# Giving each expert's first tile a fixed place: the hand-over between the attention stage and the expert stage

## The chip, the cores and the metric

One core of a Trainium2 chip. The metric is the device time of one execution in microseconds (us), median of several. Engines: PE (TensorE, matmuls; PEld is its weight load), DVE (VectorE), ACT (ScalarE), POOL (GpSimd), SP (SyncE, which here only issues DMAs). All run in parallel, each in its own program order, and meet at semaphores.

## The reference

One decoder layer on 64 sequences of 64 tokens of 128 features, so 4096 tokens.

```python
x = _layernorm(x + attn(x))            # banded self attention, no softmax
x = _layernorm(x + xattn(x, ctx))      # 16 heads, top 10% of the keys kept, softmax
aff = x @ centroids.T                  # 8 experts
eid = argmax(aff);  alpha = sigmoid(sum(x * centroids[eid]))
xln = layer_norm(x) * ln_g[eid] + ln_b[eid]
ffn = relu(xln @ w1[eid] + b1[eid]) @ w2[eid] + b2[eid]   # 128 -> 512 -> 128, of the token's own expert
out = _layernorm(x + alpha * ffn)
```

## The kernel before, in words

**Stage one** (attention and routing) takes 256 tokens at a time, 16 pairs of 128-token units, through a software pipeline of seven stages; turn i works on pair i in its first stage, pair i-1 in its second, and so on. The last stage, in turn i, scatters the rows of pair i-6: POOL issues one indirect DMA per unit (L481) that writes each token's row (128 features, gate, token number, mean, reciprocal deviation) into the DRAM tensor `slots`. There each of the 8 experts owns a region of 4224 rows, and a token goes to the next free row of its expert's region; `filled` holds the next free row of each. Semaphore `scattered` counts the landed scatters.

**The hand-over.** When the last pair is routed, DVE writes `pad_row` (L897), and SP and ACT each write 128 padding rows behind the last token of four regions (`pad_regions`, L297 to L301: a register load of the row, then a DMA), so that a partly filled tile ends in rows with a token number that no store accepts. Meanwhile DVE works out the table of tiles (L898 to L930), one small operation after the other, each waiting for the one before it (`listed`): 40 tiles of 128 rows at most, expert by expert, the unused ones pointing to a region of padding. PE brings the table from partitions into one row (L1214). DVE packs it into `row_code` (where a pair of tiles lies) and `round_code` (which experts it has); `table_done` counts these two.

**Stage two** (experts) takes the tiles by pairs, 20 of them, through a pipeline of four stages (`expert_turn` on each engine, 23 turns): *scale* (normalise, transpose, scale; ACT copies the expert's first weights to `w1_own`), *hidden* (first matmul, relu), *result* (second matmul, residual, statistics), *store*. `pipeline` writes turns 0 to 5 out one by one, runs turns 6 to 19 in a loop of seven rounds of two, and writes out turns 20 to 22, in which no new pair enters (the drained turns). SP loads the tiles (`load_rows`, L376 to L388) into the double buffer `g_in`. POOL, in one turn: copy the token numbers of pair i-2 (L508), store pair i-3 with one indirect DMA per unit (L514), then double the residual and copy the side columns of pair i (L523, L524). Every engine takes the experts of a round from a register (`round_experts`, L291 to L294).

Before stage two starts:

```python
            pad_regions(act, range(EXPERTS // 2, EXPERTS))   # ACT
            act.wait_ge(table_done, 2)
            ...
            sp.wait_ge(table_done, 2)                        # SP, then load_rows(0), which also waits:
                    sp.wait_ge(padded, 16 * (EXPERTS + 1))
                    sp.wait_ge(scattered, 16 * 2 * PAIRS)
```

DVE and PE wait for `table_done` too, and `round_code` is loaded from turn 0 on.

Of the kernel before, what the change touches and what calls it, by code (L numbers as in the profile page):

```python
# [62 lines left out]
def build(nc, x, ctx, w_qkv, b_qkv, ln_w, ln_b, wq, bq, wk, bk, wv, bv, wo, bo,  # L63
          centroids, ffn_g, ffn_b, w1, b1, w2, b2, out, slots):
    es = ExitStack()
    with es:
# [94 lines left out]
        pad_row = sb("pad_row", [1, EXPERTS], I32)  # L161
        steps_i = sb("steps_i", [P, TOKENS // P], I32)
# [16 lines left out]
        tab_row = sb("tab_row", [1, 2, TILES])  # L179
# [3 lines left out]
        row_code = sb("row_code", [1, EPAIRS], I32)  # L183
# [128 lines left out]
        def _(sp):  # L312
# [57 lines left out]
            pad_regions(sp, range(0, EXPERTS // 2))  # L370


            sp.wait_ge(table_done, 2)

            def load_rows(n, odd, first=False):
                code = sp.value_load(row_code[0:1, bass.ds(n, 1)], min_val=0, max_val=2 ** (2 * R_BITS) - 1)  # L376
                rows_at = [(((code >> (R_BITS * u)) & (2 ** R_BITS - 1)) * P).with_bounds(max_val=EXPERTS * REGION)
                           for u in range(2)]
                if first:
                    for at in rows_at:  # L380
                        sp.compute_val(at)
                    sp.wait_ge(padded, 16 * (EXPERTS + 1))
                    sp.wait_ge(scattered, 16 * 2 * PAIRS)
# [14 lines left out]
        def _(pool):  # L398
# [27 lines left out]
            def more_constants():  # L426
# [20 lines left out]
                pool.iota(steps_i[:], pattern=[[P, TOKENS // P]], base=0, channel_multiplier=0).then_inc(s_iota, 1)  # L447
                pool.memset(pad_rows[:, TOK:TOK + 1], NO_TOKEN).then_inc(s_rank, 1)

            def turn(i, on, odd, given):  # L450
# [48 lines left out]
            def expert_turn(i, on, odd, expert):  # L499
                scale, hidden, result, store = on  # L500
                a, c, d = i, i - 2, i - 3
                if result:

                    after_alone(pool, (stored[odd][0], 16 * (c >> 1)),
                                      (stored[odd][1], 16 * (c >> 1)),
                                      (res_done[0], c + 1),
                                      (res_done[1], c + 1))
                    pool.tensor_copy(g_tok[:, odd, :], g_cols[:, odd, :, TOK - D]).then_inc(tok_done, 1)  # L508
                if store:
                    for u in range(2):  # L510
# [5 lines left out]
                                                oob_is_err=False).then_inc(stored[1 - odd][u], 16)  # L516
                if scale:
# [9 lines left out]
            for q in range(2):  # L527
                for u in range(2):
                    pool.wait_ge(stored[q][u], 16 * (EPAIRS // 2))


        @block.scalar
        def _(act):
# [123 lines left out]
            pad_regions(act, range(EXPERTS // 2, EXPERTS))  # L657
            act.wait_ge(table_done, 2)
# [8 lines left out]
            def expert_turn(i, on, odd, expert):  # L667
                scale, hidden, result, store = on
                a, b, d = i, i - 1, i - 3
                if store:  # L670
                    for u in range(2):
# [4 lines left out]
                if hidden:  # L676

                    own = [expert(odd, 1, u) for u in range(2)]
                    for e in own:
                        act.compute_val(e)  # L680
                for u in range(2):
# [6 lines left out]
                if scale:  # L688
                    for u in range(2):
                        own_weights(a, u, expert(odd, 0, u))  # L690

            pipeline(act, expert_turn, EXPERT_STAGES, EPAIRS, EXPERT_STAGES + 2, lambda r: round_experts(act, r))


        @block.vector
        def _(dve):
# [16 lines left out]
            def turn(i, on, odd, given):  # L713
# [57 lines left out]
                if nth(i, 4):  # L771
                    dve.wait_ge(s_iota, 9)
                    for u in range(2):
                        dve.tensor_scalar_add(rows[:, u, TOK:TOK + 1], row_no[:], float(P * u - PAIR)).then_inc(s_iota, 1)
                if nth(i, 5):
                    dve.wait_ge(s_iota, 11)
# [120 lines left out]
            dve.tensor_copy(pad_row[:], filled[0:1, :]).then_inc(pad_done, 1)  # L897
# [12 lines left out]
            listed(dve.tensor_tensor(at_row[:], at_row[:], region_no[:], ALU.add))  # L910
# [7 lines left out]
            dve.memset(pair_code[:], 0.0)  # L918
            listed(dve.tensor_copy(tab_row[:], bank_a[0:1, 0:2 * TILES].rearrange("p (c t) -> p c t", c=2)))

            by_pair = tab_row[:].rearrange("p c (n u) -> p c n u", u=2)
            listed(dve.scalar_tensor_tensor(out=pair_code[:, 2:2 + EPAIRS], in0=by_pair[:, 0, :, 1],
# [9 lines left out]
            dve.wait_ge(table_done, 2)  # L932
            dve.wait_ge(expert_in, EXPERT_IN)

            def expert_turn(i, on, odd, expert):
# [8 lines left out]
                if result:  # L944

                    own = [expert(odd, 2, u) for u in range(2)]
                    for e in own:
                        dve.compute_val(e)  # L948
                    for u in range(2):
# [5 lines left out]
                if store:  # L955
                    for u in range(2):
# [4 lines left out]
                if result:  # L961
                    for u in range(2):
# [6 lines left out]
                    for u in range(2):  # L969
                        after_alone(dve, (zz_done[u], c + 1))  # L970
                        dve.bn_stats(g_stats[:, u, :], zz[:, u, :]).then_inc(gbn_done[u], 1)  # L971
                if scale:
                    normed = [expert(odd, 0, u) for u in range(2)]
                    for e in normed:
                        dve.compute_val(e)  # L975
                if result:
                    for u in range(2):
# [14 lines left out]
        def _(pe):  # L992
# [220 lines left out]
            for n in range(2):  # L1213
                last = nc.tensor.matmul(bank_a[0:1, TILES * n:TILES * n + TILES], tile_tab[0:TILES, n:n + 1],  # L1214
                                        ident[0:TILES, 0:TILES], start=True, stop=True)
            last.then_inc(tab_ps, 1)
            pe.wait_ge(table_done, 2)
            pe.wait_ge(expert_in, EXPERT_IN)

            def expert_turn(i, on, odd, expert):  # L1220
                scale, hidden, result, store = on
                a, b, c = i, i - 1, i - 2
                if result:

                    own = [expert(odd, 2, u) for u in range(2)]
                    for e in own:
                        pe.compute_val(e)
                for u in range(2):
# [8 lines left out]
                for u in range(2):  # L1237
# [42 lines left out]
```

## Time and profile before

| | us |
|---|---|
| median of 3 runs (lowest, highest) | 400.27 (400.13, 400.67) |
| the profiled execution | 400.47 |
| its span, first to last instruction | 398.7 |
| PE busy | 326.8 (82%) |
| DVE busy | 314.7 (79%) |
| ACT busy | 256.3 (64%) |
| POOL busy | 155.8 (39%) |

The span in 40 slices of about 10 us; each digit is the busy share in tenths, PEclk the granted TensorE clock in tenths of full speed:

```profile
PE   4568999999999999999999987774099999899930
DVE  0458799999999999999999988634558888888850
ACT  1435777677687677678678766431139888888830
POOL 5611221441441441451351342121234777667661
PEclk9988999999999999999999999865569999999985
```

Read it from left to right: stage one to about slice 27, a valley around slice 28 in which PE does nothing and the clock stands at half, stage two from slice 29 to 38, and a last slice with only POOL at work. Times of rows below are us from the start of the span; a line number is that of the kernel before.

### The profile page before, as it was taken

What the parts mean: (1) busy time and instruction counts of PE and PEld (TensorE: products, weight loads), DVE (VectorE), ACT (ScalarE), POOL (GpSimd) and SP (SyncE); (2) the same over time, 40 slices, a digit from 0 to 9 for tenths busy, and PEclk for the clock granted to TensorE, in tenths of its full rate; (3) what the DMA queues carried; (4) which work ended last, traced back from release to release, by engine and by line L of the source; (5) the groups of instructions that cost most, each with busy time, mean ns of one, the idle gap of its engine ahead of it and who ended that gap; (6) DMA issues with size and microseconds to landing.
All of it is one profiled execution on the core that took longest, in us unless ns stands there. A gap on an engine that the chain in (4) does not pass through costs nothing. (4 is left out here: it accounts for less than half of the span.)

```text
span 398.7 us, 13210 instructions
## 1 busy us (share of the span) xinstructions
PE 326.8 (82%) x3364; PEld 243.3 (61%) x3396; DVE 314.7 (79%) x1550; ACT 256.3 (64%) x747; POOL 155.8 (39%) x364
## 2 busy tenths in 40 slices
PE   4568999999999999999999987774099999899930
PEld 3435576676675665665675654452089888888820
DVE  0458799999999999999999988634558888888850
ACT  1435777677687677678678766431139888888830
POOL 5611221441441441451351342121234777667661
PEclk9988999999999999999999999865569999999985
DMA  3121111111233233133133101000211212121100
GB/s 102 52 55 40 29 47 43 46 52 40 53 105 94 57 102 99 50 102 104 47 102 82 42 23 28 8 15 14 81 44 44 60 53 59 48 58 55 40 20 0
DMA packets 36272, 21.90 MB, mean 55 GB/s; under 512 B 5177, under 2 KB 34169, under 8 KB 36234
## 3 DMA queue, kind: packets, MB, share of 16 engines
q1 hardware_dynamic: 33316, 16.91, 16.4%
q0 software_dynamic: 2304, 4.27, 3.2%
q8 instruction: 16, 0.26, 0.3%
q10 hardware_dynamic: 614, 0.28, 0.2%
q14 instruction: 22, 0.18, 0.2%
HBM read 12.37 MB, written 5.39 MB: 45 GB/s over the span
## 5 line engine op out<-in xcount | busy, mean ns | idle before, releaser
L728 DVE MAX8 top<-bank_s 128x8 f32<-128x64 f32 x512 | 69.8, 211 | 7.9 <-PE bank_s L1010 7.9
L553 ACT ACTIVATE p_t<-bank_s 128x1024 f32<-128x1024 f32 x32 | 32.8, 1024 | 37.7 <-PE bank_s L1046 37.7
L686 ACT ACTIVATE h_t<-bank_s,par_t 128x128 f32<-128x128 f32 x160 | 43.6, 381 | 18.6 <-PE bank_s L1243 18.6
L481 POOL DMA_INDIRECT slots<-rows,slot x32 | 31.7, 990 | 56.2 <-DVE slot L870 51.3
L514 POOL DMA_INDIRECT out<-g_out,g_tok x40 | 39.9, 998 | 21.3 <-POOL g_tok L508 10.3
L459 POOL CAST parts<-top 128x16 bf16<-128x16 f32 x32 | 6.5, 202 | 105.3 <-DVE top L728 105.3
L1243 PE MATMUL bank_s<-g_ln_t,w_own 128*128 128x128 f32 x320 | 41.5, 285 | 0.6 <-DVE g_ln_t L985 0.5
L1243 PEld LDWEIGHTS bank_s<-g_ln_t,w_own 128*128 128x128 f32 x320 | 38.9, 199 | 2.5 <-issue 1.6
L734 DVE TENSOR_TENSOR out_of<-bank_s,top 128x1024 bf16<-128x1024 f32 x32 | 39.0, 1217 | 0.4
L1010 PE MATMUL bank_s<-k_diag,qx_t 64*64 64x512 f32 x256 | 36.4, 640 | 3.1 <-DMA k_diag<-kx_t 3.1
L1046 PEld LDWEIGHTS bank_s<-ident,prob 128*128 128x128 f32 x256 | 28.3, 144 | 16.0 <-ACT prob L559 15.6
L559 ACT ACTIVATE prob<-bank_s 128x1024 f32<-128x1024 f32 x32 | 32.6, 1019 | 5.9 <-PE bank_s L1037 5.5
L1046 PE MATMUL bank_s<-ident,prob 128*128 128x128 f32 x256 | 35.5, 283 | 0.3
L1233 PE MATMUL bank_v<-w_sb,h_t 128*128 x160 | 23.7, 293 | 5.4 <-ACT h_t L686 5.4
L664 ACT ACTIVATE w_own<-w_sb 128x512 f32 x40 | 23.8, 673 | 6.4 <-DVE round_code L930 6.4
L942 DVE TENSOR_SCALAR g_norm<-g_in 128x128 f32<-128x128 f32 x40 | 17.4, 511 | 11.2 <-issue 6.8
L1233 PEld LDWEIGHTS bank_v<-w_sb,h_t 128*128 128x128 f32 x160 | 20.5, 197 | 8.6 <-issue 8.5
L1175 PE MATMUL bank_s<-x_t,wqkv_sb 128*128 128x256 f32 x64 | 19.0, 421 | 5.2 <-ACT x_t L624 2.7
L1095 PE MATMUL bank_s<-p_t,v_diag 128*32 128x64 f32 x1024 | 18.4, 226 | 5.3 <-ACT p_t L553 5.2
L1095 PEld LDWEIGHTS bank_s<-p_t,v_diag 128*32 128x32 f32 x1024 | 16.2, 114 | 8.8 <-issue 8.8
L1233 PE MATMUL bank_c<-w_sb,h_t 128*128 x160 | 21.6, 278 | 0.0
L523 POOL TENSOR_TENSOR g_two<-g_in 128x128 f32<-128x128 f32 x40 | 16.3, 407 | 12.6 <-DMA g_in<-slots 6.8
(189 smaller groups left out, 789.4 us busy)
## 6 DMA issues: line engine op xcount, KB each, us to landing
k_diag<-kx_t SPq DMA_DIRECT2D x128, 32.0 KB, 2.0
w_sb<-in_L_ffn_w SPq DMA_DIRECT2D x16, 256.0 KB, 2.7
g_in<-slots SPq DMA_DIRECT2D x40, 66.0 KB, 1.8
x_in<-in_x SPq DMA_DIRECT2D x16, 128.0 KB, 2.8
c_in<-in_ctx SPq DMA_DIRECT2D x16, 128.0 KB, 2.1
out<-g_out,g_tok POOLq DMA_INDIRECT x40, 2.2
slots<-rows,slot POOLq DMA_INDIRECT x32, 2.3
b_sb<-in_L_ffn_b SPq DMA_DIRECT2D x8, 64.0 KB, 3.5
```

The lines of the kernel that those rows point to most:

```text
L481: pool.indirect_dma_start(out=slots[:], out_offset=bass.IndirectOffsetOnAxis(ap=slot[:, u:u + 1], axis=0), in_=rows[:, u, :], in_offset=No ...
L514: pool.indirect_dma_start(out=out, out_offset=bass.IndirectOffsetOnAxis(ap=g_tok[:, 1 - odd, u:u + 1], axis=0), in_=g_out[:, 1 - odd, u, : ...
L553: act.activation(p_t[:, u].rearrange("p j q -> p (j q)"), bank_s[:, 2 * u:2 * u + 2, :].rearrange("p b n -> p (b n)"), ACT.Copy).then_inc( ...
L559: act.activation(prob[:, u].rearrange("p h k -> p (h k)"), bank_s[:, 2 * u:2 * u + 2, :].rearrange("p b n -> p (b n)"), ACT.Exp, scale=flo ...
L686: act.activation(h_t[:, u, P * k:P * k + P], bank_s[:, u, P * k:P * k + P], ACT.Relu, bias=b1_t[:, bass.ds(own[u] * FC + k, 1)]).then_inc( ...
L728: last = dve.max(top8[:, u, h, :], bank_s[:, 2 * u + h // (HEADS // 2), SEQ * (h % (HEADS // 2)):SEQ * (h % (HEADS // 2)) + SEQ])
L734: dve.tensor_tensor(out_of[:, u], of_unit(u), top8[:, u, :, TOP - 1:TOP].to_broadcast([P, HEADS, SEQ]), ALU.is_lt).then_inc(out_done[u], 1)
L1010: last = nc.tensor.matmul(bank_s[SEQ * q:SEQ * q + SEQ, 2 * u + c, :], qx_t[half, 1 - odd, P * u + SEQ * q:P * u + SEQ * q + SEQ], k_diag[ ...
L1046: last = nc.tensor.transpose(bank_s[:, 2 * u + j // 4, P * (j % 4):P * (j % 4) + P], flat[:, P * j:P * j + P], ident[:])
L1095: last = nc.tensor.matmul(bank_s[32 * t:32 * t + 32, 2, at:at + SEQ], v_diag[:, odd, 2 * u + q, 4 * b + t, :], p_t[:, u, 4 * b + t, SEQ * ...
L1233: last = nc.tensor.matmul((bank_v, bank_c)[u][:, 0:D], h_t[:, u, P * k:P * k + P], w2_sb[:, bass.ds(own[u], 1), D * k:D * k + D].rearrange ...
L1243: last = nc.tensor.matmul(bank_s[:, u, P * k:P * k + P], w1_own[:, u, P * k:P * k + P], g_ln_t[:, u, :], start=True, stop=True)
```

## The change

The first four pairs of tiles become fixed: pair n holds the first 128 rows of the regions of experts 2n and 2n+1. Their place and their experts are constants in the code, so nothing of them is read from the table; the table now lists only the other tiles (`EXTRAS`, 32). For that the first 128 rows of every region are filled with padding rows in stage one, ahead of the first scatter, and the padding at the end of a region is put no earlier than its second tile. The wait for `table_done` goes from the start of stage two to the round of turns 4 and 5 on ACT, DVE and PE, and to the fifth pair's load on SP. ACT now writes all eight padding blocks, after it has copied the first weights. Tile 40 (unit 1 of the last pair) is no longer computed or stored. In the drained turns POOL stores before it copies token numbers; in all others the order is kept.

```diff
+EXTRAS = TILES - EXPERTS
+FIRST = EXPERTS // 2
+FIRST_ROUNDS = FIRST // 2
 def round_experts(eng, r):
+            if isinstance(r, int) and r < FIRST_ROUNDS:
+                return lambda odd, stage, u: 2 * (2 * r + odd - stage) + u
+            if nth(r, FIRST_ROUNDS):
+                eng.wait_ge(table_done, 2)
             code = eng.value_load(round_code[0:1, bass.ds(r, 1)], ...)
+        def units(n):
+            return range(1) if nth(n, EPAIRS - 1) else range(2)
 # SP
                 if i == 4:
                     sp.wait_ge(s_rank, 6)
-                    sp.dma_start(slots[EXPERTS * REGION:EXPERTS * REGION + P, :], pad_rows[:]).then_inc(padded, 16)
+                    for e in range(EXPERTS + 1):
+                        sp.dma_start(slots[e * REGION:e * REGION + P, :], pad_rows[:]).then_inc(padded, 16)
-            pad_regions(sp, range(0, EXPERTS // 2))
+            def load_first(n, odd):
+                if n == 0:
+                    sp.wait_ge(padded, 16 * (EXPERTS + 1))
+                    sp.wait_ge(scattered, 16 * 2 * PAIRS)
+                for u in range(2):
+                    after(sp, norm_done[u], n - 1)
+                    after(sp, res_done[u], n - 1)
+                    at = (2 * n + u) * REGION
+                    sp.dma_start(g_in[:, odd, u, :], slots[at:at + P, :]).then_inc(g_arrived[odd][u], 16)
+            for n in range(FIRST):
+                load_first(n, n % 2)
             sp.wait_ge(table_done, 2)
-            for n in range(4):
-                load_rows(n, n % 2, n == 0)
-            with sp.Fori(2, EPAIRS // 2) as r:
+            for n in range(FIRST, FIRST + 2):
+                load_rows(n, n % 2, n == FIRST)      # its first call waits padded >= 16 * (2 * EXPERTS + 1)
+            with sp.Fori(FIRST // 2 + 1, EPAIRS // 2) as r:
 # POOL, stage one
+                if nth(i, STAGES - 1):
+                    pool.wait_ge(padded, 16 * (EXPERTS + 1))
 # POOL, expert_turn (take_tokens: the four waits and the copy to g_tok, L504 to L508)
-                if result:
+                if result and scale:
+                    take_tokens()
                 if store:
-                    for u in range(2):
+                    for u in units(d):
...
+                if result and not scale:
+                    take_tokens()
 # ACT
-            pad_regions(act, range(EXPERTS // 2, EXPERTS))
-            act.wait_ge(table_done, 2)
             act.wait_ge(expert_in, EXPERT_IN)
-                if scale:
+                if scale and not nth(a, 0):
                     for u in range(2):
                         own_weights(a, u, expert(odd, 0, u))
+            for u in range(2):
+                own_weights(0, u, u)
+            pad_regions(act, range(EXPERTS))
 # DVE
-            dve.tensor_copy(pad_row[:], filled[0:1, :]).then_inc(pad_done, 1)
+            dve.tensor_tensor(pad_row[:], filled[0:1, :], second_no[:], ALU.max).then_inc(pad_done, 1)
-            dve.memset(pair_code[:], 0.0)
+            dve.memset(pair_code[:, 0:2], 0.0)
+            dve.memset(pair_code[:, 2 + EPAIRS:], 0.0)
+            for n in range(FIRST):
+                last = dve.memset(pair_code[:, 2 + n:3 + n], float((2 * n + 1) * 2 ** E_BITS + 2 * n))
-            dve.wait_ge(table_done, 2)
             dve.wait_ge(expert_in, EXPERT_IN)
 # PE
-            pe.wait_ge(table_done, 2)
             pe.wait_ge(expert_in, EXPERT_IN)
 # in expert_turn of ACT, DVE and PE: hidden, result and store run over units(...) in place of range(2)
```

What is left out here: a constant `second_no` (one more small DVE operation in turn 4 of stage one), the table's counts (tiles beyond the first) and sizes (32 in place of 40), and `compute_val` skipped where the expert is a constant.

## Rows read from the trace of the kernel before

**Rows 1.** Stretch, length, busy PE, PEld, DVE, ACT, POOL (count), clock, DMA share, GB/s.
```profile
280.00:290.00 10.00, 1.17 (x6) 0.58 (x6) 5.32 (x29) 1.25 (x3) 3.07 (x6) 0.50 0.30 82
305.00:310.00 5.00, 4.96 (x41) 4.56 (x41) 4.53 (x16) 4.60 (x17) 3.70 (x8) 1.00 0.19 49
```

**Rows 2.** Timeline of the hand-over: start, us, engine, line, operation [idle before <-releaser].
```profile
282.31 0.96 POOL L481 DMA_INDIRECT slots<-rows,slot  x1 [0.30 <-issue]
284.80 0.08 DVE L918 MEMSET pair_code<- 1x26 f32 x1 [0.61 <-PE bank_a L1214]
285.55 0.16 DVE L930 SCALAR_TENSOR_TENSOR round_code<-two_codes 1x12 int32<-1x12 f32 x1
286.87 38.26 SPq L388 DMA_DIRECT2D g_in<-slots  x19
288.73 0.34 DVE L942 TENSOR_SCALAR g_norm<-g_in 128x128 f32<-128x128 f32 x1 [3.02 <-DMA g_in<-slots]
289.85 0.41 DVE L985 TENSOR_SCALAR g_ln_t<-bank_s,par_t 128x128 f32<-128x128 f32 x1 [0.18 <-PE bank_s L1250]
290.66 3.76 PE L1243 MATMUL bank_s<-g_ln_t,w_own 128*128 128x128 f32 x16 [0.46 <-DVE g_ln_t L985]
292.92 1.14 ACT L686 ACTIVATE h_t<-bank_s,par_t 128x128 f32<-128x128 f32 x4 [5.23 <-PE bank_s L1243]
294.64 1.73 PE L1233 MATMUL bank_v<-w_sb,h_t 128*128 x8
305.42 2.02 PE L1243 MATMUL bank_s<-g_ln_t,w_own 128*128 128x128 f32 x16
```

**Rows 3.** ACT's padding DMAs (tile slots: ns min/median/max, first and last start) and weight copies (timeline).
```profile
L301 ACTq DMA_DIRECT2D slots<-pad_rows x4: 362/387/411, 281.3 to 284.6; - x4
286.55 1.15 ACT L664 ACTIVATE w_own<-w_sb 128x512 f32 x2 [6.44 <-DVE round_code L930]
```

**Rows 4.** DMA issues from 275 to 300: KB each, median us from issue to landing.
```profile
g_in<-slots SPq DMA_DIRECT2D x10, 66.0 KB, 1.9
slots<-pad_rows SPq DMA_DIRECT2D x4, 66.0 KB, 2.1
slots<-rows,slot POOLq DMA_INDIRECT x4, 2.4
```

**Rows 5.** Granted TensorE clock in stretches of 2 us (columns as in rows 1).
```profile
294.00:296.00 2.00, 2.00 (x11) 2.00 (x11) 0.81 (x3) 1.44 (x6) 0.00 (x0) 0.50 0.26 68
296.00:298.00 2.00, 2.00 (x20) 2.00 (x20) 1.40 (x6) 0.80 (x2) 0.00 (x0) 0.99 0.02 4
```

**Rows 6.** Timeline of the drained turns, POOL and DVE.
```profile
380.42 0.18 POOL L524 COPY g_cols<-g_in 128x4 f32<-128x4 f32 x1
381.01 0.18 POOL L508 CAST g_tok<-g_cols 128x2 uint32<-128x2 f32 x1 [0.41 <-POOL g_cols L524]
381.86 1.01 POOL L514 DMA_INDIRECT out<-g_out,g_tok  x1 [0.67 <-POOL g_tok L508]
383.14 0.60 DVE L959 TENSOR_SCALAR g_out<-zz,g_mv,g_rstd 128x128 f32<-128x128 f32 x2
385.47 0.18 POOL L508 CAST g_tok<-g_cols 128x2 uint32<-128x2 f32 x1 [1.32 <-issue]
385.48 0.60 DVE L959 TENSOR_SCALAR g_out<-zz,g_mv,g_rstd 128x128 f32<-128x128 f32 x2 [0.54 <-ACT g_rstd L675]
386.32 0.97 POOL L514 DMA_INDIRECT out<-g_out,g_tok  x1 [0.67 <-DVE g_out L959]
390.16 0.97 POOL L514 DMA_INDIRECT out<-g_out,g_tok  x1 [0.30 <-issue]
```

**Rows 7.** DMA issues from 378 to the end: us from issue to landing.
```profile
out<-g_out,g_tok POOLq DMA_INDIRECT x8, 2.1
```

**Rows 8.** Timeline of SP's queue in stage one (start, us, tile, count).
```profile
51.25 0.58 SPq L362 DMA_DIRECT2D slots<-pad_rows  x1
60.15 5.06 SPq L349 DMA_DIRECT2D k_diag<-kx_t  x8
```

More of the change, by code:

```diff
@@ L368, in _ @@
                 feed(i, [i - k < PAIRS for k in range(3)], i % 2)
-            pad_regions(sp, range(0, EXPERTS // 2))
+            def load_first(n, odd):
[9 more added lines that the diff above has]
+                load_first(n, n % 2)
             sp.wait_ge(table_done, 2)
             def load_rows(n, odd, first=False):
-                code = sp.value_load(row_code[0:1, bass.ds(n, 1)], min_val=0, max_val=2 ** (2 * R_BITS) - 1)
+                code = sp.value_load(row_code[0:1, bass.ds(n - FIRST, 1)], min_val=0, max_val=2 ** (2 * R_BITS) - 1)
                 rows_at = [(((code >> (R_BITS * u)) & (2 ** R_BITS - 1)) * P).with_bounds(max_val=EXPERTS * REGION)
@@ L670, in expert_turn @@
                 if store:
-                    for u in range(2):
+                    for u in units(d):
                         act.wait_ge(gmv_done[u], d + 1)
@@ L679, in expert_turn @@
                     for e in own:
-                        act.compute_val(e)
-                for u in range(2):
+                        if not isinstance(e, int):
+                            act.compute_val(e)
+                for u in units(b):
                     if hidden:
@@ L909, in _ @@
             listed(dve.tensor_scalar(at_row[:], starts[:], row_no[:], -float(P), ALU.subtract, ALU.mult))
-            listed(dve.tensor_tensor(at_row[:], at_row[:], region_no[:], ALU.add))
+            listed(dve.scalar_tensor_tensor(out=at_row[:], in0=at_row[:], scalar=float(P), in1=region_no[:], op0=ALU.add,
+                                            op1=ALU.add))
             listed(dve.tensor_tensor(at_own[:], at_row[:], mine[:], ALU.mult))
@@ L917, in _ @@
             dve.wait_ge(tab_ps, 1)
[L918 to L919 removed]
+            dve.memset(pair_code[:, 0:2], 0.0)
+            dve.memset(pair_code[:, 2 + EPAIRS:], 0.0)
+            for n in range(FIRST):
+                last = dve.memset(pair_code[:, 2 + n:3 + n], float((2 * n + 1) * 2 ** E_BITS + 2 * n))
+            listed(dve.tensor_copy(tab_row[:], bank_a[0:1, 0:2 * EXTRAS].rearrange("p (c t) -> p c t", c=2)))
             by_pair = tab_row[:].rearrange("p c (n u) -> p c n u", u=2)
[L922 removed]
+            listed(dve.scalar_tensor_tensor(out=pair_code[:, 2 + FIRST:2 + EPAIRS], in0=by_pair[:, 0, :, 1],
                                             scalar=float(2 ** E_BITS), in1=by_pair[:, 0, :, 0], op0=ALU.mult, op1=ALU.add))
@@ L947, in expert_turn @@
                     for e in own:
-                        dve.compute_val(e)
-                    for u in range(2):
+                        if not isinstance(e, int):
+                            dve.compute_val(e)
+                    for u in units(c):
                         after(dve, zz_done[u], c)
@@ L955, in expert_turn @@
                 if store:
-                    for u in range(2):
+                    for u in units(d):
                         after(dve, stored[1 - odd][u], 16 * (d >> 1))
@@ L961, in expert_turn @@
                 if result:
-                    for u in range(2):
+                    for u in units(c):
                         after(dve, gout_done[u], c)
@@ L968, in expert_turn @@
                                                  in1=g_two[:, odd, u, :], op0=ALU.mult, op1=ALU.add).then_inc(zz_done[u], 1)
-                    for u in range(2):
+                    for u in units(c):
                         after_alone(dve, (zz_done[u], c + 1))
@@ L974, in expert_turn @@
                     for e in normed:
-                        dve.compute_val(e)
+                        if not isinstance(e, int):
+                            dve.compute_val(e)
                 if result:
-                    for u in range(2):
+                    for u in units(c):
                         after_alone(dve, (gbn_done[u], c + 1))
@@ L1213, in _ @@
             for n in range(2):
-                last = nc.tensor.matmul(bank_a[0:1, TILES * n:TILES * n + TILES], tile_tab[0:TILES, n:n + 1],
-                                        ident[0:TILES, 0:TILES], start=True, stop=True)
+                last = nc.tensor.matmul(bank_a[0:1, EXTRAS * n:EXTRAS * n + EXTRAS], tile_tab[0:EXTRAS, n:n + 1],
+                                        ident[0:EXTRAS, 0:EXTRAS], start=True, stop=True)
             last.then_inc(tab_ps, 1)
-            pe.wait_ge(table_done, 2)
             pe.wait_ge(expert_in, EXPERT_IN)
@@ L1226, in expert_turn @@
                     for e in own:
-                        pe.compute_val(e)
-                for u in range(2):
+                        if not isinstance(e, int):
+                            pe.compute_val(e)
+                for u in units(c):
                     if result:
@@ L1236, in expert_turn @@
                         last.then_inc(y_ps[u], 1)
-                for u in range(2):
+                for u in units(b):
                     if hidden:
```

16 lines of the change are left out of this document (9 added, 7 removed).

## The prediction

> **What bounds the kernel now.** The page's slices come first: PE is full in stage one and in stage two, with a valley between them and a tail after them. Windows by stretch then put numbers to the two sides: from 280 to 290 PE works 1.17 of 10 us at half clock, while from 305 to 310 it works 4.96 of 5 [rows 1]. So in the written-out turns PE is the bound, and what moves the start of PE's work moves all that follows. The timeline of the valley gives the order [rows 2]: the last scatter is issued at 282.31, DVE has the table at 285.71 (285.55 + 0.16), SP issues the first tile's load at 286.87, DVE can normalise it only at 288.73 (its idle time of 3.02 ends with that DMA), PE's first expert matmuls start at 290.66. The reader is to see that a table which the first tiles hardly need stands in front of their load. At the other end POOL's own order is the last thing that ends: the chain of waits finishes with four stores in a row, from 386.32 to 391.13 [rows 6].
>
> **The head, part by part.** In the profiled execution the first load waits for padding and table. After the change it waits for the scatters alone.
> - The last scatter lands at 282.31 + 2.4 = 284.71 [rows 2, 4].
> - From landing to SP's issue: now 1.16 us pass between the table's end and the issue (285.71 to 286.87), with a register load and arithmetic in it. The new issue has constants only, so the delay lies between 0 and 1.16. I take 0.2, near the lower end, because what fills the 1.16 goes. Issue at 284.9.
> - The load takes what it takes now, 288.73 - 286.87 = 1.86 [rows 2], so DVE starts at 286.77. That is 1.96 us earlier. With both ends of the delay: 286.57 to 287.73, a gain of 1.0 to 2.16.
> - DVE's table is still ahead of its first tile in program order, and grows by five memsets at 0.08 [rows 2], from 285.71 to 286.11. That is below 286.77, so the wait for the load hides it; if the load came at once, 286.11 would cap the gain at 2.62.
> - What is late next: transposition and scaling of unit 0 (288.73 to 290.66, 1.93 us) move along unchanged. Turns 0 to 3 lose the register work on DVE, ACT and PE. I count it as nothing, since PE is full there [rows 1] and these engines wait for it; between nothing and a few tenths of gain.
>
> **ACT's eight padding blocks.** ACT had four, SP four. ACT's starts lie (284.6 - 281.3) / 3 = 1.1 us apart [rows 3]. Eight that begin at 281.3 start last at 281.3 + 7 x 1.1 = 289.0 and are issued by 289.4. If the two weight copies (1.15 us, moved ahead of them) push them back in full, 290.55. Queued behind them on ACT is the relu of pair 0, which begins at 292.92 now [rows 2] and at 290.96 after the shift. It also has slack: its first group takes 1.14 and PE takes it up at 294.64, so it may start 0.58 later (292.92 + 1.14 = 294.06) without moving PE. The cover is therefore 290.96 + 0.58 - 290.55 = 0.99 us in the worse order, 2.14 in the better one. Cost 0; every tenth by which a block takes longer than 1.1 would use 0.8 of the cover. The extra tiles' load needs these blocks landed, by 290.55 + 2.1 = 292.65; it is the fifth pair, and its buffer comes free with turn 3, far later.
>
> These blocks now fly beside the first loads. The two queues ran together before too: padding from SP landed in 2.1 beside ACT's, the loads alone in 1.9 [rows 4]. I keep 1.86 and put 0.2 into the range. The Trainium skill (DMA: Bandwidth & Descriptors, section "Issuing engines are not separate DMA queues") says that DMAs from different issuing engines share the same DMA engines and interleave; by it the head would gain 1.76 in place of 1.96, which the two rows bear out in size.
>
> **Stage one.** SP issues nine padding blocks in place of one, at 51.25, each 0.58 [rows 8]: they end near 51.25 + 9 x 0.6 = 56.7. Behind them in SP's queue are two loads of pair 5 (x and context, taken at the same 0.6 each: 57.9) and then the eight copies to `k_diag`, which now start at 60.15. So 2.2 us of slack hide 8 x 0.6 = 4.8 us of new issue time, and the two input loads are wanted a whole turn later. POOL's new wait for these blocks is in turn 6, two turns later. Cost 0; bounds 0 and, at 1.1 us a block (the spacing with a register load), 51.25 + 9.9 + 1.2 - 60.15 = 2.2. I take the static spacing, as these rows are static.
>
> **The tail.** POOL's last step of the loop ends at 380.42 + 0.18 = 380.60 [rows 6]. Now a token copy follows (381.01), stores of pair 17 (381.86 and one more), then a token copy that has to wait until these stores have landed (385.47), and only then the stores of pair 18 and 19, four that start (390.16 - 386.32) / 3 = 1.28 apart. After the change, with the gaps of the same rows (0.30 between stores, 0.67 from token copy to store):
> - stores of pair 17 at 380.60 + 0.30 = 380.90 and 382.18, ended 383.16;
> - token copy of pair 18: 0.18, with 0 to 0.41 before it (the gap at 381.01); I take 0.2, so 383.54;
> - stores of pair 18 at 384.21 and 385.49, ended 386.47. Their data is there: DVE begins pair 18's output at 383.14, 0.30 a unit;
> - token copy of pair 19 by 386.85. It waits for pair 17's stores, landed by 382.18 + 2.1 = 384.3 [rows 7]: no wait left;
> - the only store of pair 19 at 387.52, in place of 390.16. DVE has its data by 385.8 today, earlier with one unit.
> The gain is 2.64 us: 1.28 for the dropped store, the rest for the wait. With all gaps at their long end (0.67 before the first store, 0.41 before both copies) the last store is at 388.3, gain 1.85; with none, 3.2. What follows the last store (391.13 to the end of the span, 398.7) I leave as it is. Dropping unit 1 of pair 19 on PE, ACT and DVE shortens work that is not last here: 0.
>
> **The loop.** Turns 6 to 19 keep their code and order, so 0.
>
> **Sum.** 1.96 + 2.64 = 4.6 us, out of the profiled execution's own 400.47 (span 398.7 and 1.77 around it): 395.87. The median of the runs shown is 0.2 lower, so I forecast 395.7.
>
> **Rivals.**
> 1. *The forecast:* both ends pay. For it: each step is a chain of few instructions with its row. Chance 0.62.
> 2. *The clock rises where it did.* PE was at half clock until 296 [rows 5], 5.4 us after its first dense matmuls at 290.66. Sixteen matmuls took 3.76 us at half and 2.02 at full clock [rows 2]. If the rise does not move with the work, 2 us more of PE's work run at 1.2 in place of 2.4 GHz, and 1.0 us of the head is given back: 396.7. Against it: work starts sooner after the last stage's, and the rise could as well come earlier by as much, 394.7. The Trainium skill (TensorE: Matmul & The Clock Gate, section on the HAM clock gate) says that the gate's rhythm runs freely and is not started by the kernel, so by it the rise need not follow the work; one execution can't show that. Chance 0.16.
> 3. *One end pays half.* ACT's blocks eat the head: at 1.4 us apart they end at 281.3 + 1.15 + 7 x 1.4 + 0.4 = 292.65, 1.1 behind the 291.54 at which relu must begin. Or POOL's gaps are long (0.8 less). 396.5 to 397.6. For it: ACT's cover is one microsecond. Against it: SP no longer issues its own register-fed blocks beside ACT's. Chance 0.14.
> 4. *Slower: stage one is held by the padding.* The nine blocks stand in front of loads and of the `k_diag` copies on which PE's scores wait. From (60.15 - 51.25 - 1.2) / 9 = 0.86 us a block on the copies start late; at 1.37 the delay, 9 x 1.37 + 1.2 - 8.9 = 4.6, takes all that is gained, and at 1.6 it is 6.7 us: 402.4. For it: stage one is full on PE and DVE, nothing later gives time back. Against it: 0.58 in the row. Chance 0.05.
> 5. *It does not do what it says:* the first tile is still held by DVE's table, and the drained turns are bound by DVE, so both ends stay: 400.3. Against it: 286.11 is before 286.77, and DVE's last output at 385.48 is before the store at 387.52. Chance 0.03.
>
> **Numbers.** Faster by over 0.2% (0.8 us; about what a measurement of this kernel can tell) has rivals 1 to 3, 0.92; within 0.2% is rival 5, 0.03; slower rival 4, 0.05. Range: low end from both best bounds and an early clock, 400.27 - 2.16 - 3.2 - 0.6 = 394.3; high end from a head of 1.0 and a tail of 1.85, 400.27 - 2.85 = 397.4, plus 0.3 for the clock: 397.7.
>
> **What would show it.** Head: the first tile's load issued near 285 with DVE's first normalisation near 286.8, and PE's first expert matmuls near 288.7; ACT's padding ended before its first relu, whose idle time ends with PE. Tail: nothing but one token copy between pair 17's and pair 18's stores, five stores, and the last of them about 6.9 us after POOL's last step of the loop (387.52 - 380.60) in place of 9.6. Stage one: the `k_diag` copies still near 60. Wrong it would be if the loop's turns got longer, if relu waited for ACT's own queue, or if the span's end moved away from the last store.

## The result and the profile after

The changed kernel takes 395.72 us (median of four runs, 394.53 to 396.83) against 400.2 for the kernel before; the ratio is 0.9889, 95% interval 0.9857 to 0.992. The forecast was 395.7; that the two agree to a few hundredths is luck, as the interval of the gain is 3.2 to 5.7 us. The profiled execution took 395.79, 4.7 less than that of before, with a span of 393.8, 4.9 less.

The hand-over in the changed kernel, timeline as in [rows 2]:

```profile
281.48 7.74 ACTq L309 DMA_DIRECT2D slots<-pad_rows  x8
282.54 0.95 POOL L504 DMA_INDIRECT slots<-rows,slot  x1 [0.30 <-issue]
284.89 5.27 SPq L391 DMA_DIRECT2D g_in<-slots  x8
285.85 0.16 DVE L965 SCALAR_TENSOR_TENSOR round_code<-two_codes 1x12 int32<-1x12 f32 x1
287.08 1.01 DVE L976 TENSOR_SCALAR g_norm<-g_in 128x128 f32<-128x128 f32 x2 [1.07 <-DMA g_in<-slots]
288.70 3.72 PE L1279 MATMUL bank_s<-g_ln_t,w_own 128*128 128x128 f32 x16
290.88 1.14 ACT L713 ACTIVATE h_t<-bank_s,par_t 128x128 f32<-128x128 f32 x4 [9.50 <-PE bank_s L1279]
294.32 2.02 PE L1279 MATMUL bank_s<-g_ln_t,w_own 128*128 128x128 f32 x16
```

SP issues the first load at 284.89, before the table is ready (286.01), and 2.35 us after the last scatter was issued; before it was 4.56 after it. DVE still waits for that load, now from the table's end on: its idle time of 1.07 ends with the DMA. ACT's eight padding DMAs end at 289.22, and its relu at 290.88 was released by PE, not by its own queue.

The drained turns, POOL and DVE, timeline as in [rows 6]:

```profile
378.09 0.18 POOL L552 COPY g_cols<-g_in 128x4 f32<-128x4 f32 x1
378.62 1.01 POOL L540 DMA_INDIRECT out<-g_out,g_tok  x1 [0.35 <-DVE g_out L994]
379.93 0.97 POOL L540 DMA_INDIRECT out<-g_out,g_tok  x1 [0.30 <-issue]
380.90 0.20 POOL L531 CAST g_tok<-g_cols 128x2 uint32<-128x2 f32 x1
381.94 0.97 POOL L540 DMA_INDIRECT out<-g_out,g_tok  x1 [0.84 <-POOL g_tok L531]
383.22 0.97 POOL L540 DMA_INDIRECT out<-g_out,g_tok  x1 [0.31 <-DVE g_out L994]
384.19 0.20 POOL L531 CAST g_tok<-g_cols 128x2 uint32<-128x2 f32 x1
385.23 0.97 POOL L540 DMA_INDIRECT out<-g_out,g_tok  x1 [0.84 <-issue]
```

Five stores; the token copies begin the moment a store has ended, and none waits for a landing.

Busy time by stretch, columns as in [rows 1]:

```profile
290.00:300.00 10.00, 9.94 (x78) 9.72 (x78) 5.52 (x22) 7.47 (x26) 1.15 (x5) 0.89 0.16 32
291.00:292.00 1.00, 1.00 (x6) 1.00 (x6) 0.00 (x0) 1.00 (x4) 0.00 (x0) 0.50 0.33 79
292.00:293.00 1.00, 1.00 (x10) 1.00 (x9) 0.36 (x2) 0.51 (x3) 0.00 (x0) 0.89 0.00 0
```

The clock rises after 292, and from 290 PE is full.

Where the 4.9 us of span come from, by landmarks of the two profiled executions (before, after):

| stretch | before | after | gain |
|---|---|---|---|
| start to last scatter's issue | 282.31 | 282.54 | -0.23 |
| last scatter to first expert matmuls of pair 0 | 8.35 | 6.16 | 2.19 |
| from there to those of pair 1 | 6.44 | 5.62 | 0.82 |
| pair 1 to pair 19 | 80.80 | 81.29 | -0.49 |
| pair 19 to POOL's last step of the loop | 2.70 | 2.66 | 0.04 |
| that step to the start of the last store | 9.56 | 6.96 | 2.60 |
| last store to the end of the span | 8.5 | 8.5 | 0.0 |

### The profile page after: what moved, and what is told of

Read it like the earlier page. It is cut to its first block and busy times, and to the rows that moved or that the text cites. A ratio compares the mean times of both kernels' runs of the same rounds, so it can differ in the third digit from the quotient of the medians.

```text
span 393.8 us, 12982 instructions
## 1 busy us (share of the span) xinstructions
PE 327.1 (83%) x3379; PEld 242.1 (61%) x3380; DVE 314.0 (80%) x1551; ACT 255.5 (65%) x741; POOL 154.3 (39%) x363
## 5 line engine op out<-in xcount | busy, mean ns | idle before, releaser
L713 ACT ACTIVATE h_t<-bank_s,par_t 128x128 f32<-128x128 f32 x156 | 42.6, 382 | 22.6 <-PE bank_s L1279 22.6
L540 POOL DMA_INDIRECT out<-g_out,g_tok x39 | 38.9, 996 | 22.6 <-POOL g_tok L531 9.5
L1279 PE MATMUL bank_s<-g_ln_t,w_own 128*128 128x128 f32 x312 | 40.6, 285 | 0.3
L1279 PEld LDWEIGHTS bank_s<-g_ln_t,w_own 128*128 128x128 f32 x312 | 38.0, 199 | 2.0 <-issue 1.5
L1046 PE MATMUL bank_s<-k_diag,qx_t 64*64 64x512 f32 x256 | 34.9, 616 | 3.6 <-DMA k_diag<-kx_t 3.2
L1269 PE MATMUL bank_v<-w_sb,h_t 128*128 (+1 forms) x160 | 23.1, 287 | 6.6 <-ACT h_t L713 5.1
L1269 PEld LDWEIGHTS bank_v<-w_sb,h_t 128*128 128x128 f32 x160 | 19.7, 190 | 10.2 <-issue 10.1
L1211 PE MATMUL bank_s<-x_t,wqkv_sb 128*128 128x256 f32 x64 | 19.9, 438 | 5.0 <-ACT x_t L652 2.5
L690 ACT ACTIVATE w_own<-w_sb 128x512 f32 (+1 forms) x40 | 23.8, 673 | 0.0
L1269 PE MATMUL bank_c<-w_sb,h_t 128*128 (+1 forms) x152 | 20.4, 277 | 0.0
L613 ACT ACTIVATE kx_t<-bank_a,bk_row,odd_row 128x256 f32<-128x256 f32 x32 | 16.4, 571 | 5.8 <-PE bank_a L1108 5.8
```

The lines of the kernel that those rows point to most:

```text
L540: pool.indirect_dma_start(out=out, out_offset=bass.IndirectOffsetOnAxis(ap=g_tok[:, 1 - odd, u:u + 1], axis=0), in_=g_out[:, 1 - odd, u, : ...
L713: act.activation(h_t[:, u, P * k:P * k + P], bank_s[:, u, P * k:P * k + P], ACT.Relu, bias=b1_t[:, bass.ds(own[u] * FC + k, 1)]).then_inc( ...
L1046: last = nc.tensor.matmul(bank_s[SEQ * q:SEQ * q + SEQ, 2 * u + c, :], qx_t[half, 1 - odd, P * u + SEQ * q:P * u + SEQ * q + SEQ], k_diag[ ...
L1269: last = nc.tensor.matmul((bank_v, bank_c)[u][:, 0:D], h_t[:, u, P * k:P * k + P], w2_sb[:, bass.ds(own[u], 1), D * k:D * k + D].rearrange ...
L1279: last = nc.tensor.matmul(bank_s[:, u, P * k:P * k + P], w1_own[:, u, P * k:P * k + P], g_ln_t[:, u, :], start=True, stop=True)
```

## Experiments

The time of one kernel scatters by 2 to 6 us from run to run (the kernel before: 398.63 to 403.91 in one series), more than most single steps are worth. So each experiment is read twice: by its median beside the kernel before on the same chip, and by the same landmarks in its profile. The rise of the clock is worked out from the granted clock of stretches of 0.5 us. The landmarks are, in the order of the columns: start of the last scatter to the issue of the first load; from there to DVE's first normalisation; start of the last scatter to the first expert matmuls; from there to the rise of the clock; end of POOL's last step of the loop to the start of the last store.

| kernel | median (before beside it) | ratio, 95% interval | scatter to load | load to DVE | scatter to matmuls | matmuls to clock rise | POOL's last loop step to last store |
|---|---|---|---|---|---|---|---|
| before | | | 4.56 | 1.86 | 8.35 | 5.4 | 9.56 |
| changed | 395.72 (400.2) | 0.989, 0.986 to 0.992 | 2.35 | 2.19 | 6.16 | 3.5 | 6.96 |
| changed, again | 396.21 (401.0) | 0.989, 0.984 to 0.994 | 2.37 | 2.10 | 6.09 | 3.9 | 6.99 |
| head only | 397.48 (401.0) | 0.992, 0.988 to 0.996 | 2.37 | 1.99 | 5.98 | 3.3 | 9.57 |
| stores first only | 400.23 (401.0) | 0.998, 0.994 to 1.001 | 4.68 | 1.91 | 8.34 | 4.0 | 8.40 |
| tile 40 only | 398.84 (401.0) | 0.997, 0.994 to 1.000 | 4.56 | 1.80 | 8.33 | 3.5 | 8.34 |
| table first | 397.38 (400.85) | 0.993, 0.990 to 0.996 | 3.56 | 2.56 | 7.74 | 4.7 | 6.98 |
| padding twice | 394.79 (400.85) | 0.986, 0.981 to 0.990 | 2.37 | 2.26 | 6.25 | 3.7 | 6.97 |
| padding after the load | 402.39 (400.85) | 1.005, 1.002 to 1.007 | 2.34 | 1.96 | 5.92 | 2.8 | 6.97 |
| padding split | 395.14 (400.85) | 0.986, 0.982 to 0.989 | 2.44 | 2.41 | 6.47 | 3.4 | 6.98 |
| tokens on DVE | 394.51 (401.5) | 0.985, 0.979 to 0.990 | 2.45 | 2.51 | 6.57 | 2.8 | 6.12 |
| split and tokens | 394.61 (401.5) | 0.986, 0.981 to 0.991 | 2.48 | 2.29 | 6.39 | 3.1 | 6.13 |
| loads apart | 396.23 (401.31) | 0.986, 0.982 to 0.990 | 2.35 | 2.07 | 6.04 | 3.6 | 6.98 |
| apart and tokens | 394.75 (401.31) | 0.984, 0.980 to 0.988 | 2.46 | 2.46 | 6.54 | 3.4 | 6.12 |

The theory under test: both ends pay, about 2.2 us where the first load no longer stands behind the table, and 2.6 us where POOL no longer waits for a landing and stores one tile less. Rivals: a lucky clock, a gain lost again in the loop, and covers (ACT's, SP's) thinner than reckoned.

**The changed kernel again.**

> The changed kernel once more, for a tighter interval and a second profile. Theory (both ends pay: head 2.2, clock by chance 0.8, loop -0.5, tail 2.6): median 395 to 396.5, 4.0 to 5.0 under the kernel before. Rival (a part of the 4.5 is a lucky clock rise in the profiled execution): the rise comes 5 us or more after the first dense matmuls, as in the kernel before, and the gain falls to 3.5 to 4.

The landmarks repeat within 0.1 us at both ends, the gain is 4.4 us (1 - 0.989 of 401; interval 2.5 to 6.3), and the rise came 3.9 us after the matmuls. The loop did not repeat: from pair 1 to pair 19 it took 82.48 for 81.29, so in this profile it gave back 1.7 where 0.5 had been expected. The theory holds for the two ends; clock and loop are taken up below.

**The head alone.** The drained turns and tile 40 as before:

```diff
-            return range(1) if nth(n, EPAIRS - 1) else range(2)
+            return range(2)
-                if result and scale:
+                if result:
                     take_tokens()
...
-                if result and not scale:
-                    take_tokens()
...
```

> The changed kernel with the old tail: tile 40 is computed and stored again and POOL copies tokens before it stores in the drained turns too. Theory: it keeps the head alone, 1.6 to 2.4 under the kernel before (397.8 to 398.6); the last store starts 9.5 us after POOL's last step of the loop, as before. Rival (head gain is eaten in the loop, all of the gain is the tail): 400.

```profile
377.68 0.18 POOL L550 COPY g_cols<-g_in 128x4 f32<-128x4 f32 x1
382.73 0.19 POOL L531 CAST g_tok<-g_cols 128x2 uint32<-128x2 f32 x1 [1.33 <-issue]
387.43 0.97 POOL L540 DMA_INDIRECT out<-g_out,g_tok  x1 [0.31 <-issue]
```

POOL's old tail is back to the hundredth: 387.43 - 377.86 = 9.57, with the second token copy at 382.73 behind the landing of pair 17's stores. The head stays at 5.98. The median gains 3.5 us, more than the 1.6 to 2.4 expected; its interval, 1.8 to 4.6, holds the 2.2 to 2.4 of the landmarks and excludes the rival's zero.

**Stores first alone, and tile 40 alone**, each on the kernel before:

```diff
-                if result:
-                    ...
+                if result and scale:
+                    take_tokens()
                 if store:
...
+                if result and not scale:
+                    take_tokens()
```

> The kernel before with one edit: in the drained turns POOL stores before it copies token numbers; tile 40 stays. Theory: 9.56 becomes 6.96 + 1.28 = 8.24 us from POOL's last step of the loop to its last store, so 1.3 faster (398.9). Rival (DVE's output of the last pair is late and takes the place of the wait): the last stores wait for DVE, gain under 0.5.

```profile
379.19 0.18 POOL L528 COPY g_cols<-g_in 128x4 f32<-128x4 f32 x1
386.48 0.98 POOL L516 DMA_INDIRECT out<-g_out,g_tok  x1 [0.84 <-POOL g_tok L508]
387.77 0.97 POOL L516 DMA_INDIRECT out<-g_out,g_tok  x1 [0.31 <-issue]
```

The last store starts 387.77 - 379.37 = 8.40 us after the loop's last step, 1.16 less than before; 1.3 was expected. The last pair's stores were released by POOL's own token copy, not by DVE, so the rival falls. The median alone (interval from 2.2 faster to 0.4 slower) could not have told 1.2 from nothing.

The other half is the diff's `units` on POOL, ACT, DVE and PE, without the new order:

> The kernel before with one edit: tile 40 (unit 1 of the last pair) is not computed or stored; POOL keeps its old order. Theory: one store less in POOL's last row, 1.28 faster (398.9), the wait for pair 17's stores stays. Rival (the drained turns are bound by PE and DVE, which lose a unit too): more than 1.6 faster.

```profile
379.61 0.18 POOL L528 COPY g_cols<-g_in 128x4 f32<-128x4 f32 x1
384.73 0.19 POOL L512 CAST g_tok<-g_cols 128x2 uint32<-128x2 f32 x1 [1.33 <-issue]
388.13 0.97 POOL L518 DMA_INDIRECT out<-g_out,g_tok  x1 [0.30 <-issue]
```

388.13 - 379.79 = 8.34, 1.22 less than before; 1.28 was expected, and the token copy at 384.73 still waits for the landing. 1.16 and 1.22 make 2.38, and together they save 2.60.

**The table put back in front of the load.**

```diff
                     sp.wait_ge(scattered, 16 * 2 * PAIRS)
+                    sp.wait_ge(table_done, 2)
```

> The changed kernel with one wait put back: SP waits for the finished table before its first load, whose place is still a constant. Theory (the load stood behind the table): SP issues at about 286.1 in place of 284.9, the first normalisation and all after it come 1.2 later, so 1.0 to 1.4 slower than the changed kernel. Rival (what counted was the register work on the way, not the table): under 0.4 slower.

```profile
280.58 0.96 POOL L505 DMA_INDIRECT slots<-rows,slot  x1 [0.30 <-issue]
283.90 0.16 DVE L966 SCALAR_TENSOR_TENSOR round_code<-two_codes 1x12 int32<-1x12 f32 x1
284.14 6.66 SPq L392 DMA_DIRECT2D g_in<-slots  x8
286.70 1.01 DVE L977 TENSOR_SCALAR g_norm<-g_in 128x128 f32<-128x128 f32 x2 [2.64 <-DMA g_in<-slots]
```

The load follows the table's end (284.06) by 0.08 and comes 1.21 us later after the scatter than in the changed kernel. PE's matmuls come 1.58 later (7.74 for 6.16), since this load also took 2.56. Its median is 1.2 over the changed kernel's repeat, from another series. So of the 2.2 us, about 1.2 hang on the table itself; the rest of the way to 4.56 is the register work, 1.0 us that this kernel does not have either.

**More padding in stage one.**

```diff
                     for e in range(EXPERTS + 1):
-                        sp.dma_start(slots[e * REGION:e * REGION + P, :], pad_rows[:]).then_inc(padded, 16)
+                        for k in range(1 if e == EXPERTS else 2):
+                            at = e * REGION + k * P
+                            sp.dma_start(slots[at:at + P, :], pad_rows[:]).then_inc(padded, 16)
...
```

The counts of the waits for `padded`, left out here, grow by the eight blocks.

> The changed kernel with eight more padding blocks in stage one (the second tile of each region too), 17 in place of 9 on SP's queue. Theory (these blocks are hidden by SP's slack of about 3 us before the copies to k_diag): 17 x 0.52 = 8.8 us use up the slack and 1 us more, so k_diag is issued near 63 in place of 61.75 and the time is 0 to 1.2 us longer. Rival (stage one paid for the nine blocks already, by writes beside its loads): over 1.5 longer.

SP's queue, with 17 blocks and, for comparison, with nine in the changed kernel's repeat:

```profile
52.29 8.38 SPq L377 DMA_DIRECT2D slots<-pad_rows  x17
61.81 7.17 SPq L361 DMA_DIRECT2D k_diag<-kx_t  x8
```

```profile
52.45 4.77 SPq L375 DMA_DIRECT2D slots<-pad_rows  x9
61.16 5.11 SPq L361 DMA_DIRECT2D k_diag<-kx_t  x8
```

The copies to `k_diag` behind 17 blocks start 0.65 later and take 2 us longer to issue, and the next turn's start at 75.66, for 75.58 with nine. The median, 394.79, is no longer than the changed kernel's; up to 1.2 longer had been expected. Nine blocks are hidden; with 17 SP's room before the copies is used up, and no cost of that shows in the median.

**ACT's cover taken away.**

```diff
+            act.wait_ge(g_arrived[0][1], 16)
             pad_regions(act, range(EXPERTS))
```

> The changed kernel, but ACT starts its eight end padding blocks only when the first tile has arrived. It takes away the padding beside the first loads, and the cover that hid the padding on ACT. Theory: the first load lands in 1.9 in place of 2.2, but ACT is free only 8 x 1.06 + 1 after 287, at 296, and relu of pair 0, wanted at 290.9 (by 291.5 at the latest), is 4 to 5 late: 3.5 to 4.8 slower than the changed kernel. Rival (relu has more slack, or the loop takes the delay up): under 2.

```profile
286.49 7.74 ACTq L309 DMA_DIRECT2D slots<-pad_rows  x8
294.34 2.18 ACT L713 ACTIVATE h_t<-bank_s,par_t 128x128 f32<-128x128 f32 x8 [14.65 <-issue]
```

The relu starts when the eighth block is issued and not before; its idle time of 14.65 is its own queue's. From the last scatter it starts at 13.49 in place of 8.34, 5.15 later, and the median is 6.2 over the changed kernel's repeat (another series), where 3.5 to 4.8 had been expected. A part of it may be the clock's: PE worked 0.86 of the 3.5 us from 289.5 to 293 and not at all in the next one, and its granted clock, 0.99 in the first of these stretches, was 0.50 from 293 to 299.5. Eight blocks take 7.7 us of ACT's queue; that they cost nothing in the change rests on their start, right behind `pad_row`.

**Is the first load stretched by the padding?** Four blocks on SP behind its first loads:

```diff
-            pad_regions(act, range(EXPERTS))
+            pad_regions(act, range(EXPERTS // 2))
...
             for n in range(FIRST):
                 load_first(n, n % 2)
+            pad_regions(sp, range(EXPERTS // 2, EXPERTS))
```

> The changed kernel with four of the end padding blocks on ACT (done by 285.5) and four on SP behind the loads of the first four pairs. Theory (the padding beside the first loads stretched them from 1.9 to 2.2): first normalisation 0.2 to 0.3 earlier; the fifth pair's load comes after SP's blocks at about 297 and may cost some tenths: same within 0.4, faster by 0.3 at best. Rival (the stretch has another cause): the first load still takes 2.2.

```profile
287.27 1.01 DVE L977 TENSOR_SCALAR g_norm<-g_in 128x128 f32<-128x128 f32 x2 [1.39 <-DMA g_in<-slots]
```

The load was issued at 284.86, just as the last of ACT's four blocks was (281.36 + 3.56 = 284.92), and took 2.41; these blocks land 1.6 us after their issue in the median, so the last one still flew beside the first half of the load. With no block out yet it took 1.96, with all eight 1.99 to 2.56. The gain that the theory had forecast did not come, and the load's time does not follow the number of blocks; that the padding has no part in it is not shown, as one profile alone of this kind is without it. Then the loads behind it on its own queue:

```diff
+                if n == 1:
+                    sp.wait_ge(g_arrived[0][0], 16)
+                    sp.wait_ge(g_arrived[0][1], 16)
```

> The changed kernel, with SP holding the loads of the second pair until both of the first have arrived. Why the first load takes 2.0 to 2.6 us in the changed kernels (1.8 to 1.9 before) is open: without padding beside it it took 1.96 in one kernel, with half the padding 2.41 in another. Theory (it shares its queue with the three loads that SP now issues 0.37 apart behind it): 1.9 again, matmuls 0.2 to 0.4 earlier. Rival (padding or scatters beside it, or chance): 2.0 to 2.6 as before.

> The same hold of the second pair's loads, on the kernel in which DVE copies the last two pairs' token numbers: a second sample of the first load, and the sum of the two. Theory: first load 1.9; from POOL's last step of the loop to the last store 6.1; about 1.1 under the changed kernel. Rival: first load 2.0 to 2.6, so 0.8 under it.

2.07 and 2.46: this theory falls. In all eleven profiles with fixed places the first load took 1.96 to 2.56 us, in the three with table places 1.80 to 1.91. In those three the last padding block was issued over 2 us before the load and had landed. So without padding beside it the load took 1.80 to 1.96 (four profiles), with some beside it 1.99 to 2.56 (ten). That would fit the padding as the cause, but the four differ from the ten in other ways too, and why stays open.

**A shorter tail.** DVE copies the last two pairs' token numbers, so that POOL only stores:

```diff
+                if nth(i, EPAIRS):                                  # DVE, turn 20
+                    for u in range(2):
+                        dve.wait_ge(res_done[u], EPAIRS)
+                    dve.tensor_copy(g_tok_last[:], g_cols[:, :, :, TOK - D]).then_inc(last_tok, 1)
...
-                if result and not scale:                            # POOL
-                    take_tokens()
```

The stores of these two pairs read the new tile and wait for `last_tok`; that is left out here.

> The changed kernel, with the token numbers of the last two pairs copied by DVE in turn 20 into a tile of their own, so that POOL's five stores of the drained turns follow one another. Theory (POOL's order still ends the kernel): from POOL's last step of the loop to the start of the last store 0.35 + 4 x 1.3 = 5.55 us in place of 6.96, so 1.4 faster than the changed kernel. Rival (DVE's output of the last pair takes the place of the copies): the last store waits for DVE, gain under 0.7.

```profile
380.50 0.59 DVE L996 TENSOR_SCALAR g_out<-zz,g_mv,g_rstd 128x128 f32<-128x128 f32 x2
381.89 0.96 POOL L544 DMA_INDIRECT out<-g_out,g_tok_last  x1 [0.94 <-DVE g_out L996]
384.44 0.97 POOL L544 DMA_INDIRECT out<-g_out,g_tok_last  x1 [0.30 <-issue]
```

6.12 in place of 6.96: 0.84 gained of the 1.4 expected. The copy costs DVE 0.15, but the third store now waits 0.94 with DVE's output of pair 18 as its releaser. So the rival holds for half: with POOL's copies gone, DVE is late next. With the split padding it was:

> The token copies on DVE and the end padding split between ACT and SP, together. Theory: the two gains are at opposite ends and add up, 1.4 + 0.2, so about 1.5 under the changed kernel. Rival (a start that is earlier by tenths is taken back in the loop): 1.4 at best.

6.13 at the tail, and nothing at the head. The three kernels with the copy on DVE have medians of 394.5 to 394.75, the changed kernel 395.7 to 396.2; the landmarks show 0.84 of that, while the intervals of the times overlap.

## Why the prediction was right, and where it missed

**The first load.** From the scatter's landing to SP's issue it had 0.2; measured, with its 2.4 for the landing, the issue came 2.34 to 2.48 after the scatter's start wherever it did not wait for a table, so the delay is below 0.1, and 0.25 was gained here. The load itself had 1.86 and took 2.19: this term was too small by 0.3. Its reason in the prediction (padding beside it, for which 0.2 went into the range) is neither shown nor refuted. The Trainium skill's sentence on interleaving (DMA: Bandwidth & Descriptors, section "Issuing engines are not separate DMA queues") agrees with the padding and the loads being in flight at once, but what that costs no run here settles.

**Transposing and scaling.** The prediction moved 1.93 us along unchanged; it took 288.70 - 287.08 = 1.62, and 1.61 or 1.62 in all eleven profiles with fixed places. The register work that it counted as nothing was worth 0.3 here, before PE is full: PE's matmuls began 0.40 behind the end of unit 0's scaling (289.85 + 0.41 = 290.26) before, where PE's queue still had register instructions behind its load of `round_code` until 290.61, and 0.06 behind it now. With the shorter delay it more than made good what the load lost, and the head came to 2.19 for 1.96.

**The table.** DVE ended it at 286.01, which is 285.78 on the scale of the scatter before, against 286.11 reckoned; the load hid it.

**ACT's blocks.** Issued 1.06 apart, ended 289.2, the relu released by PE. Rival 3 did not happen; the run without the cover put its price at 5 to 6 us.

**Stage one.** Nine blocks took 4.63 on SP's queue, the copies to `k_diag` behind them were not late:

```profile
53.13 4.63 SPq L375 DMA_DIRECT2D slots<-pad_rows  x9
61.75 5.07 SPq L361 DMA_DIRECT2D k_diag<-kx_t  x8
```

These rows are 1.6 to 1.9 us later than in [rows 8]; 1.6 of that stood before the padding was issued (the second pair's copies start at 31.77 for 31.24, the third's at 47.22 for 45.62). Over the fourteen profiles the last scatter lies between 280.6 and 283.2, with and without the padding; the latest is that with 17 blocks, 0.6 behind the changed kernel's. Rival 4 did not happen: a block took 0.51 (4.63 / 9), and its condition was 0.86.

**The tail.** 2.60 for 2.64. Two of its gaps were off and cancel: a token copy follows a store at once (0.2 had been taken), and the next store starts 0.84 behind it (0.67 taken). The best bound of 3.2 does not come out of the gaps as the prediction states them: without those before the copies the gain is 3.04, without that before the first store too 3.34. Only the low end of the range, 394.3, hangs on it, and it would be 394.5 or 394.2.

**The clock.** Rival 2, that the rise stays where it was, did not happen: it came at 292.2 where it had been at 296.05, 3.84 earlier for work that began 1.96 earlier. But it does not follow the work at a fixed distance either: over the profiles it came 2.8 to 5.4 us after the first expert matmuls. The kernel before had been profiled at the late end, so most of the 0.82 us of profiled gain (6.44 to 5.62 between the matmuls of pair 0 and 1) is chance. The two other kernels with the old head show it: 5.78 and 5.73 for the same stretch, with the rise after 4.0 and 3.5. The Trainium skill (TensorE: Matmul & The Clock Gate, section "Part 1: The HAM clock gate") has it that the gate runs freely and is not started by the kernel; the traces agree in that the distance differs from profile to profile.

**The loop.** Counted as 0, it gave back 0.49, and this step missed; that the loop's turns get longer is a sign of being wrong that the prediction had named. Its sum was right because the clock's luck and the loop's loss are opposite: 4.6 forecast, 2.19 + 2.60 = 4.79 at the two ends, +0.82, -0.49 and -0.2 for the rest. From pair 1 to pair 19 the three kernels with the old head took 80.8 to 81.1 us, the eleven with the new one 80.8 to 83.4 (81.0 and 82.0 on average). Most of the difference lies where the loop begins (pairs 5 to 7: 9.2 to 10.1 against 9.2 to 11.5).

What it hangs on is a landing, the same buffer wait as in the tail. POOL's copy of pair 2's token numbers may start only when pair 0's second store has landed. That copy in the changed kernel's repeat and in the loads apart:

```profile
304.58 0.19 POOL L531 CAST g_tok<-g_cols 128x2 uint32<-128x2 f32 x1 [1.33 <-DMA out<-g_out,g_tok]
305.23 0.19 POOL L534 CAST g_tok<-g_cols 128x2 uint32<-128x2 f32 x1 [2.55 <-issue]
```

In the five profiles that took 82.5 us or more, the store landed 3.1 to 4.4 us after its start and the copy stood 1.28 to 2.55 behind POOL's step before it. In the three with the old head and in the five with the new one up to 81.3 it landed after 2.3, and the copy stood 0.41 behind; the eleventh (padding after the load, 82.0) lies between, with 2.7 and 0.87. With the copy the doubling of pair 4 comes later, and with that the load of pair 6, which needs its buffer. In the slowest of these, the loads apart, DVE's waits from 310 to 317 read (engine, line, releaser: total, times, longest):

```profile
DVE g_norm L979 <- DMA g_in<-slots: 2.7, 3, 1.6
```

So the loads that are late there are late behind POOL. Why the store lands later in these five, by the earlier start or by chance, eleven profiles against three do not settle.

## What to carry to other kernels

When a table computed at run time stands between two stages, look for the entries that are known beforehand: they can start on constants while the rest is still computed, and the gain is the time from the last real dependency to the table's use, register loads included. In drained turns the order that is best for a full pipeline can be wrong: nobody waits for the step that was put first, and a buffer wait that is mostly hidden in the loop stands bare. Where a step is hidden on another engine's queue, count its room and test it by taking the cover away: here the same eight DMAs cost nothing or 6 us, by their start alone.

## What the runs showed that had not been expected

The later part of the loop is paced by POOL's own order, not by PE. One turn of POOL in the changed kernel's loop (timeline):

```profile
367.99 0.42 POOL L551 TENSOR_TENSOR g_two<-g_in 128x128 f32<-128x128 f32 x1
369.43 0.29 POOL L531 CAST g_tok<-g_cols 128x2 uint32<-128x2 f32 x1 [0.40 <-POOL g_cols L552]
370.29 1.01 POOL L540 DMA_INDIRECT out<-g_out,g_tok  x1 [0.58 <-POOL g_tok L531]
371.61 1.04 POOL L540 DMA_INDIRECT out<-g_out,g_tok  x1 [0.30 <-issue]
372.67 0.41 POOL L551 TENSOR_TENSOR g_two<-g_in 128x128 f32<-128x128 f32 x1
```

4.68 us, and each gap (0.40 before the token copy, 0.58 before the first store, 0.30 between the stores) is released by POOL itself. So it is from 327 to 374, where POOL's waits read in full (as above):

```profile
POOL out L540 <- POOL g_tok L531: 6.2, 10, 0.7
POOL g_tok L531 <- POOL g_cols L552: 4.0, 10, 0.4
POOL out L540 <- issue: 3.0, 10, 0.3
```

PE's turns are 4.65 apart there and 4.1 to 4.5 in the written-out turns. The prediction had it that what moves the start of PE's work moves all that follows; in the loop this holds only as far as POOL starts earlier too. A kernel that shortens POOL's turn was not run.
